# One decoder layer on one core: the stretch from the end of the recurrence to the routing of the experts

**Profile.** How to read it: one execution, slowest core, us unless ns; L and a number is a source line. 1 busy time by engine, 2 the same in 40 slices (tenths; PEclk the granted TensorE clock), 3 DMA queues, 4 the chain that set the end, 5 groups by cost and what they waited for, 6 DMA issues and landing times.

```text
span 473.9 us, 13604 instructions
## 1 busy us (share of the span) xinstructions
PE 402.7 (85%) x4701; PEld 306.7 (65%) x4701; DVE 363.5 (77%) x1553; ACT 243.4 (51%) x789; POOL 145.9 (31%) x240
## 2 busy tenths in 40 slices
PE   7999999999999999999997761699999999996000
PEld 4556776887888888888885661356776777674000
DVE  5678998888888888888886358867977898793284
ACT  1452666334343343443433253539888988861053
POOL 0056354223031120312203010241354345323384
PEclk9999999999999999999997685599999999999555
DMA  8769400201102011110200001064466545000582
GB/s 278 226 205 409 164 1 3 69 3 34 55 23 66 0 40 48 33 55 0 78 4 24 1 3 45 18 216 129 113 228 205 181 136 178 29 30 28 184 275 97
DMA packets 38238, 46.36 MB, mean 98 GB/s; under 512 B 4155, under 2 KB 32702, under 8 KB 38202
## 3 DMA queue, kind: packets, MB, share of 16 engines
q1 hardware_dynamic: 34474, 35.80, 23.4%
q0 software_dynamic: 3200, 9.40, 5.9%
q10 hardware_dynamic: 528, 0.69, 0.5%
HBM read 34.91 MB, written 11.01 MB: 97 GB/s over the span
## 4 chain that ended last, share of the span: by engine, by line
PE 60%; DVE 14%; ACT 8%; issue 8%; DMA 4%; POOL 3%; SPq 0%; ACTq 0%; POOLq 0%; DVEq 0%
PE bank L876 59%; ACT arena L788 3%; DMA wbuf<-in_w 2%; ACT arena L779 2%; DMA wbuf<-ybuf 1%; DVE kp L1743 1%; DVE vp L1723 1%; DMA bz<-in_b_rows 1%; ACT arena L818 1%; POOL rs L606 1%; PE bank L1252 1%; DVE ub L1331 1%; ACT kp L788 1%; DVE h L1342 1%; DVE mb L1333 1%
## 5 line engine op out<-in xcount | busy, mean ns | idle before, releaser
L623 ACT ACTIVATE rzb<-bank 128x32 f32<-128x32 f32 x128 | 25.4, 199 | 93.3 <-PE bank L876 93.2
L876 PE MATMUL bank<-h,whp 128*128 128x32 f16 x1143 | 59.2, 183 | 0.4 <-DVE h L1345 0.4
L876 PE MATMUL bank<-arena 128*128 128x320 f16 x384 | 54.6, 299 | 0.5 <-DVE arena L1770 0.5
L876 PE MATMUL bank<-arena,kp 128*128 128x320 f16 x384 | 54.5, 299 | 0.0
L1331 DVE TENSOR_TENSOR_SCAN ub<-rzb,bank 128x32 f32<-128x32 f32 x128 | 27.8, 218 | 28.9 <-ACT rzb L623 26.8
L626 ACT ACTIVATE nb<-ub 128x16 f32<-128x16 f32 x128 | 27.9, 218 | 42.2 <-DVE ub L1331 42.2
L876 PEld LDWEIGHTS bank<-arena 128*128 128x128 f16 x384 | 37.2, 99 | 15.0 <-DVE arena L1770 1.0
L876 PEld LDWEIGHTS bank<-arena,kp 128*128 128x128 f16 x384 | 37.3, 98 | 14.1
L876 PEld LDWEIGHTS bank<-h,whp 128*128 128x128 f16 x1143 | 40.8, 96 | 8.3 <-DVE h L1345 0.6
L876 PEld LDWEIGHTS bank<-hsb,at_w 66*64 66x64 f32 x256 | 25.1, 135 | 27.1 <-DVE hsb L1337 14.6
L577 POOL DMA_INDIRECT ybuf<-arena,six x24 | 24.1, 1006 | 59.3 <-DVE arena L1785 54.5
(11 more groups left out here) (214 smaller groups left out, 947.1 us busy)
## 6 DMA issues: line engine op xcount, KB each, us to landing
wbuf<-in_w SPq DMA_DIRECT2D x16, 1024.0 KB
ybuf<-zero POOLq DMA_DIRECT2D x8, 512.0 KB, 7.7
wbuf<-ybuf SPq DMA_DIRECT2D x16, 256.0 KB, 5.9
xin_t<-in_xT SPq DMA_DIRECT2D x16, 128.0 KB, 2.3
arena<-in_ctxT SPq DMA_DIRECT2D x4, 512.0 KB, 7.6
xfin_t<-in_xT SPq DMA_DIRECT2D x16, 128.0 KB, 2.2
xres<-in_xtok SPq DMA_DIRECT2D x16, 128.0 KB, 2.1
x_d<-x SPq DMA_DIRECT2D x8, 256.0 KB, 2.4
```

Source lines behind the costliest of these rows:

```text
L623: nc.scalar.activation(od(rzb[:]), RZ[j][:, s * 2 * B:(s + 1) * 2 * B], ACT.Sigmoid).then_inc(q["r_ready"], 1)
L876: return nc.tensor.matmul(out_, lhsT, rhs, start=start, stop=stop, skip_group_check=True)
```

**Old kernel.**

| what | us |
|---|---|
| median of 3 runs (lowest, highest) | 478.04 (474.75, 478.34) |
| the profiled execution | 475.74 |
| its span, first to last instruction | 473.9 |
| busy: PE, DVE, ACT, POOL | 402.7, 363.5, 243.4, 145.9 |
| mean granted clock of TensorE | 0.921 |

**Reference program.**

```
probs = softmax(xf @ gate_w + gate_b); topk_p, topk_i = top_k(probs, 2)
rank = cumsum(mask, axis=0); slot = where(mask & (rank <= C), rank - 1, C)
h = relu(x_pad[idx] @ w1 + b1); out = (h @ w2 + b2) * weight; final.at[idx].add(out)
```

**Modification.** It has these parts:

- In steps 14 and 15 of the last group TensorE runs 4 products each of 512 columns on zeros (`keep_clock(PE_LAST)`), 6 between the last part of mix 6 and the scores of group 7 (`PE_TURN`), and 2 between the back products of group 6 and the mix of group 7 (`PE_SPLIT`). The 24 ahead of the gathered rows become 18 (`PE_WAIT`).
- The softmax runs in three parts (tiles 0 to 11, 12 and 13, 14 and 15). The first one's `soften` stands on VectorE ahead of the norm of tile 14, and its exponential on ScalarE right behind the last gates.
- On VectorE the statistics of tile 15 stand ahead of the decay of group 6; the index searches are spread over eight calls: of 3, 1, 2, 2 and 1 tiles between the steps of group 7, of 3 tiles behind `var_2` 7, and of 2 and 2 tiles at the end.
- `rot_q` of group 7 goes from GpSimd to VectorE.
- The back products of group 7 go to TB and FB instead of QB and SC, and TensorE no longer waits for x2 of group 6 ahead of them. x2 of group 6 is written by ScalarE, behind the squares of expert 0, and its shift by VectorE; GpSimd waits for it before it overwrites the scale `rs2`.
- The product of the norm of expert 0's weights goes to bank 3 instead of 6.

Its core (the new arguments `banks` of `stats_2`, `logits`, `norm_2` and `back`, and the same calls with other names are left out):

```diff
...
 RET_DOWN = 2.0 ** -8
-PE_WARM, PE_WAIT, PE_MORE = 9, 24, 4
+PE_WARM, PE_WAIT, PE_MORE = 9, 18, 4
+PE_LAST, PE_TURN, PE_SPLIT = 4, 6, 2
 CC = {}
 _at = 0
 for _name, _w in (("ident", P), ("cosq", N), ("sinq", N), ("cosk", N), ("sink", N), ("mask", N),
...
                 iteration(g)
             rstd_1(TILES - 2)
             rstd_1(TILES - 1)
-            for h in range(HD):
-                rot_q(CHUNKS - 1, h)
             rstd_2(CHUNKS - 2)
+            pool.wait_ge(q["x2_ready"], 2 * (CHUNKS - 1) + 1)
             rstd_2(CHUNKS - 1)
             def norms(e):
...
             second()
             with act.Fori(2, CHUNKS) as g:
                 iteration(g)
+            def exponentials(part):
+                a, b = SOFT[part]
+                act.wait_ge(q["rt"], RT_EXP[part])
+                nc.scalar.activation(pe_[:, a:b, :], pe_[:, a:b, :], ACT.Exp).then_inc(q["ract"], 1)
             gates(TILES - 1, 1)
+            exponentials(0)
             ret_high(CHUNKS - 2)
             x1T_copy(CHUNKS - 1, 0)
             x1T_copy(CHUNKS - 1, 1)
...
                 nc.scalar.activation(quarter(w1p[j][0], w2p[j][0], p), quarter(w1t[j], w2t[j], p), ACT.Copy,
                                      scale=wscl[j][:, p // 2:p // 2 + 1]).then_inc(q["w_hi"], 1)
-            def exponentials(part, a, b):
-                act.wait_ge(q["rt"], RT_EXP[part])
-                nc.scalar.activation(pe_[:, a:b, :], pe_[:, a:b, :], ACT.Exp).then_inc(q["ract"], 1)
-            exponentials(0, 0, TILES - 4)
             q_high(CHUNKS - 1, 0)
             q_high(CHUNKS - 1, 1)
             x1R_copy(CHUNKS - 1)
             ret_high(CHUNKS - 1)
             act.wait_ge(q["w_late"], 80)
             squares(0, 0, 0)
-            exponentials(1, TILES - 4, TILES)
+            act.wait_ge(q["lg_ready"], 2 * (CHUNKS - 1) + 1)
+            norm_2(CHUNKS - 2, 0)
+            norm_2(CHUNKS - 2, 1)
+            exponentials(1)
+            exponentials(2)
             squares(1, 1, 0)
             def rows_high(e, j):
                 act.wait_ge(q["xtr_ready"], e + 1)
...
                 if part == 1:
                     last.then_inc(q["pv_ready"], 1)
-            def back(c):
-                for j, bk in enumerate((QB, SC)):
+            def back(c, banks=(QB, SC)):
+                for j, bk in enumerate(banks):
                     for h in range(HD):
                         if j == 0:
                             pe.wait_ge(q["res_ready"], 2 * c + 1 + h)
...
                         in_a(2 * g + 2, 0)
                     if has_next and s == 15:
                         in_b(0)
+                    if not has_next and s >= 14:
+                        keep_clock(PE_LAST)
+            def keep_clock(n, bk=NS[0]):
+                for i in range(n):
+                    mm(bk[:], ones16[:], no)
             no = zero[:].bitcast(F16)[0:3 * 32, :]
             pe.wait_ge(q["pz_ready"], 2)
...
             q_proj(c, 0)
             q_proj(c, 1)
             mix(c - 1, 1)
+            keep_clock(PE_TURN)
             scores(c, 0, True)
             scores(c, 1, True)
             back(c - 1)
+            keep_clock(PE_SPLIT, TB)
             mix(c, 0, True)
             mix(c, 1, True)
-            pe.wait_ge(q["x2_ready"], 2 * c + 1)
-            back(c)
+            back(c, (TB, FB))
             pe.wait_ge(q["rt"], RT_CUM)
             flat = [x[:].rearrange("p e k -> p (e k)") for x in (pre, msk, suf)]
...
             second()
             with dve.Fori(2, CHUNKS) as g:
                 iteration(g)
-            n, c = TILES - 1, CHUNKS - 1
-            stats_1(n - 1)
-            norm_1(n - 1, 0)
-            fuse(n, 1, 0)
-            fuse(n, 1, 1)
-            decay(c - 1)
-            stats_1(n)
-            norm_1(n, 1)
-            ret_low(c - 1)
             step = [0]
             def then(ins):
...
                 ins.then_inc(q["rt"], 1)
                 dve.wait_ge(q["rt"], step[0])
-            def soften(a, b, part):
+            def soften(part):
+                a, b = SOFT[part]
                 def bk(ap):
                     return ap.unsqueeze(2).to_broadcast([P, b - a, E])
...
                 then(nc.vector.tensor_tensor(pe_[:, t, :], lg[:, t, :], bk(mx[:, t]), ALU.subtract))
                 assert step[0] == RT_EXP[part], step[0]
-            def largest(a, b, part):
+            def largest(part):
+                a, b = SOFT[part]
                 dve.wait_ge(q["ract"], part + 1)
                 for k in range(a, b):
                     last = nc.vector.max(top[:, k, :], pe_[:, k, :])
...
                 for k in range(a, b):
                     last = nc.vector.max_index(topi[:, k, :], top[:, k, :], pe_[:, k, :])
-                then(last)
-            soften(0, TILES - 4, 0)
+                return last
+            def shift_2(c):
+                dve.wait_ge(q["rstd2"], c + 1)
+                nc.vector.scalar_tensor_tensor(nm2[:], mv2[:, :, 0], -1.0, rs2[:], ALU.mult, ALU.mult).then_inc(q["shift2"], 1)
+            def rot_q(c, h):
+                dve.wait_ge(q["qmul_ready"], 2 * c + 2)
+                op = (ALU.subtract, ALU.add)[h]
+                nc.vector.tensor_tensor(qr[:, h, :], tm[:, 2 * h, :], tm[:, 2 * h + 1, :], op).then_inc(q["qr_ready"], 1)
+            n, c = TILES - 1, CHUNKS - 1
+            stats_1(n - 1)
+            soften(0)
+            norm_1(n - 1, 0)
+            fuse(n, 1, 0)
+            fuse(n, 1, 1)
+            stats_1(n)
+            decay(c - 1)
+            norm_1(n, 1)
+            ret_low(c - 1)
+            largest(0)
+            choose(0, 3)
             rotate(c, 0)
+            choose(3, 4)
             rotate(c, 1)
+            rot_q(c, 0)
+            rot_q(c, 1)
             q_low(c)
             residual(c - 1, 0)
             residual(c - 1, 1)
+            choose(4, 6)
             decay(c, NS[0])
+            choose(6, 8)
             ret_low(c)
             stats_2(c - 1)
             var_2(c - 1)
-            largest(0, TILES - 4, 0)
-            for j in range(2):
-                logits(c - 1, j)
-                norm_2(c - 1, j)
+            choose(8, 9)
             residual(c, 0, (NS[1], RZ[1]))
             residual(c, 1, (NS[1], RZ[1]))
-            choose(0, TILES - 4)
-            stats_2(c)
+            logits(c - 1, 0)
+            logits(c - 1, 1)
+            shift_2(c - 1)
+            soften(1)
+            stats_2(c, (TB, FB))
             var_2(c)
-            logits(c, 0)
-            logits(c, 1)
-            soften(TILES - 4, TILES, 1)
-            largest(TILES - 4, TILES, 1)
-            choose(TILES - 4, TILES)
+            choose(9, 12)
+            logits(c, 0, (TB, FB))
+            logits(c, 1, (TB, FB))
+            soften(2)
+            largest(1)
+            choose(12, 14)
+            largest(2)
+            then(choose(14, 16))
             then(nc.vector.tensor_copy(topf[:], topi[:, :, 0:2]))
             for j in range(2):
                 last = nc.vector.tensor_tensor(oh[j][:], topf[:, :, j].unsqueeze(1).to_broadcast([P, E, TILES]),
...
             nc.vector.tensor_tensor(pre[:], cum[:], msk[:], ALU.subtract)
             then(nc.vector.tensor_tensor(suf[:], cum[:, :, TILES - 1:TILES].to_broadcast([P, E, TILES]), cum[:], ALU.subtract))
             assert step[0] == RT_CUM, step[0]
-            norm_2(c, 0)
-            norm_2(c, 1)
+            norm_2(c, 0, (TB, FB))
+            norm_2(c, 1, (TB, FB))
             dve.wait_ge(q["rmm"], 1)
             R = bank[0][:, 0:E * TILES].rearrange("p (e k) -> p e k", k=TILES)
...
 INIT_V, INIT_P = 8, 3
-RT_EXP = (2, 6)
-RT_CUM = 13
+SOFT = ((0, TILES - 4), (TILES - 4, TILES - 2), (TILES - 2, TILES))
+RT_EXP = (2, 5, 7)
+RT_CUM = 15
 def _constants():
...
```

More of the change, by code:

```diff
@@ L1226, in norms @@
                 mm(bank[bk][:, 384:390], ones[:], wsum2[j][:].rearrange("p w k -> p (w k)")).then_inc(q["wnsum"], 1)
-            norms(0, 0, 6)
+            norms(0, 0, 3)
             ps = bank[1]
@@ L1408, in residual, with stats_2 @@
                                                ALU.mult, ALU.add).then_inc(q["res_ready"], 1)
-            def stats_2(c):
+            def stats_2(c, banks=(QB, SC)):
                 dve.wait_ge(q["back_ready"], c + 1)
-                for i, bk in enumerate((QB, SC)):
+                for i, bk in enumerate(banks):
                     for h in range(HD):
@@ L1422, in var_2, with logits @@
                 last.then_inc(q["var2"], 1)
-            def logits(c, j):
+            def logits(c, j, banks=(QB, SC)):
                 dve.wait_ge(q["rstd2"], c + 1)
@@ L1427, in logits, with norm_2 @@
                     dve.wait_ge(q["x2_ready"], 2 * c + 2)
-                bk = (QB, SC)[j]
+                bk = banks[j]
                 nc.vector.scalar_tensor_tensor(lg[:, bass.ds(2 * c + j, 1), :].rearrange("p o e -> p (o e)"), bk[:, P:P + E], rs2[:, j:j + 1],
                                                rgbt[:], ALU.mult, ALU.add).then_inc(q["lg_ready"], 1)
```

(4 more changed lines are left out.)

2 lines of the change are left out of this document (1 added, 1 removed).

**Effect.** Change in run time: -1.3%.

The changed kernel takes **469.38 us** (median of 4 runs, 467.94 to 471.68) against 478.19 for the kernel before on the same chip (4 runs, 474.75 to 478.42): ratio 0.9871, interval 0.9835 to 0.9907. On a second chip it took 467.58 (4 runs, 466.07 to 468.38) against 476.20 (11 runs), ratio 0.9873, interval 0.9827 to 0.9919; two more executions there, 473.37 and 473.80, were in a slow state and are not compared. Between the medians that is 8.8 and 8.6 us; the forecast was 8.3 and 468.6 us. The ratios are not the quotients of these medians (0.9816 and 0.9819) and give less: 6.2 and 6.0 us, with upper ends of 7.9 and 8.2. So the change makes the kernel faster beyond doubt, by an amount that these figures leave between some 4 and 9 us.

The account below looks back on a forecast made before the run. Between recurrence and experts, 55 us at mostly half clock pass one value from engine to engine. Gains of 7.5 + 1.3 less 0.5 for lost clock terms gave 8.3: 476.9 - 8.3 = 468.6 us, range 465.1 to 474.2.

Parts of the forecast that it names:

- Step 1: Recurrence's end: eight idle products keep full clock for tile 15's closing products, 3.0 us instead of 4.8; 1.8 gained.
- Step 8: Ahead of the gathered rows' transposes: 18 idle products instead of 24; 1.3 us gained, bounds 0.6 and 2.0.
- Step 3: Group 7's transposes, mix and q products at full clock: 4.5 us instead of 6.5; 2.0 gained.
- Step 4: Rotated q to scores: q's sums on VectorE, 2.75 us instead of 3.28, idle products hidden; 0.5 gained.
- Step 5: Scores to last mix: two idle products ahead of the mix cost 0, or 0.35 us at half clock.
- Step 2: Fusing to transposes: tile 15's statistics ahead of group 6's decay on VectorE; 1.5 us gained.
- rival A: Idle products do not hold the clock, so its gains go and six end late; gain 3.8, 473.1 us; chance 0.14.
- Step 6: Last mix to last statistics: own banks for the last back product, statistics 1.4 us earlier, cover at GpSimd 0.8.
- Step 7: Logits to routing: fewer tiles in the last maximum and search, 0.45 us less and 0.15 back; 0.3 gained.
- B: GpSimd's scale for group 7 waits for ScalarE's x2 behind squares; gain only 6.3, 470.6 us; chance 0.08.
- C: Gathers or late clock rise bind the transposes, q's sums cost GpSimd's price; gain 7.0, 469.9 us; chance 0.07.
- D: Slower: with 18 idle products TensorE idles again and expert 0 starts at half clock; over 479 us; chance 0.03.

Follow-up runs that it names:

- e2: The kernel before with only the 8, 6 and 2 idle products added, its order and banks untouched; 473.37 us, ratio 0.9961 to before.
- e4: The changed kernel plus four idle products around group 0's transposes in step 7 of the recurrence's second group; 466.73 us, ratio 0.9808 to before.
- a0: The changed kernel again, nothing edited, on the second chip; 467.58 us, ratio 0.9873 to before; its profiled run took 466.07.
- e5: e4 plus more idle products late in group 1, ahead of the closing products and ahead of group 7's transposes; 465.52 us, ratio 0.9786 to before.
- e7: The changed kernel with the last back products in the old banks and group 6's x2 on VectorE again; 467.62 us, ratio 0.9812 to before.
- e3: The changed kernel with 24 idle products instead of 18 ahead of the gathered rows; 467.10 us, ratio 0.9832 to before.
- e6: The changed kernel with 12 idle products instead of 18 ahead of the gathered rows; 471.16 us, ratio 0.9873 to before.
- e11: The changed kernel without the six idle products ahead of group 7's scores and the two ahead of its mix; 466.83 us, ratio 0.9829 to before.
- e8: The changed kernel with expert 1's squares ahead of group 6's x2 on ScalarE; 473.46 us (1 run), before 475.72.
- e10: The changed kernel with the statistics of tile 15 behind the decay of group 6 again; 467.92 us (1 run).
- e9: The changed kernel with the two rotated q sums of group 7 back on GpSimd; 467.00 us (1 run).
- e1: The changed kernel without its 16 idle products between recurrence and routing, the 18 ahead of the rows kept; 470.10 us, ratio 0.9905 to before.

**Why the prediction was right.**

**Base.** I set 476.9 between the profiled execution and the median shown; the kernel before then took 478.19 and 476.20 on the two chips. The choice was worth 1.3 us and made no difference to the sign.

**Step 1 is the term that was mis-sized in the profiled execution,** in both directions. Where the level holds it is worth 2.3 us (e2, e4, a0, e5, e7: 2.62 to 2.63), not 1.8, because the four gate products take 0.50, not 0.7, and each group begins before the last one's end: in a0 the sixth, the history products, ends 2.53 behind the first. The eight products themselves cost nothing, as forecast: in a0 the gates of the last 90 steps stand 0.6 to 0.66 us behind before's, and the last two steps add 0.01. In after's execution it was worth 0.43. I had written that a level falling between 256 and 280 would prove me wrong: it fell at 260.5, so step 1 as I put it ("if they keep the level") failed there, and the sum still came out.

**The charge for it was too small.** I charged 0.5 us, one clock term lost in four executions. Ten profiled executions have the changed kernel's idle products at the closing products (after, a0, e3, e4, e6 to e11): the level was at half in them in four (after, e3, e6, e8) and at full in six. It held there in e2 as well. In e7 and e11 it fell 0.1 us into the transposes instead, in e10 behind them. Only a0, e4 and e9 kept it through the turn. In the pair, step 1 and the charge together came out 0.9 short, which step 8 (2.21 for 1.3) made good alone; step 3 (2.36 for 2.0) and steps 4 and 5 (0.2 each) did the rest. That the sum of 8.86 stands so near to 8.3 is in part luck: errors of both signs, in terms that follow the clock.

**Step 2** came out to 0.03, and e10 gives it back alone: 1.6. **Step 3** was right in its numbers and partly wrong in its reason: I had listed it under the idle products' clock, and e1 gets the same 1.13 without one. A wait of 0.93 and not 2.57 ahead of the transposes goes with it, but doesn't secure it: of the ten executions with the new order and a wait of 0.93 or 0.94, eight ran them at full and two (e7, e11) lost the level at their start. In five of the eight (after, e1, e3, e6, e8) the closing products had been at half, and the unbroken work from them to the scores had raised the level just before, in after at 267.4. So rival A was priced too high: in e1 it lost step 1 and 0.5 behind the scores, but not step 3. The Trainium skill, TensorE: Matmul & The Clock Gate, section HAM oscillation, says of a kernel with a long wait in each round that the clock drops in each wait and the next products start slow. The traces agree for the longest waits here: behind 1.78 us the closing products ran at half both times (before, e1), and with 2.57 us ahead of the transposes the level fell each time, in before and e2 in the wait, in e10 only behind the transposes. They show besides that a short wait is no safeguard: with the same idle products and a wait of 0.92 the level fell at the closing products in four executions of ten.

**Step 4**: 0.68 for 0.5; the sums take 0.38 each on VectorE, less than the 0.42 of the decay that I took as nearest. **Step 5**: nothing lost. **Step 6**: 1.32 for 1.4; the cover at GpSimd was 1.1, not 0.8, and e8 shows what it covers. **Step 7**: 0.16 for 0.3.

**Step 8**: 2.21 for 1.3, beyond my upper bound of 2.0. The bound was sound for the last rows (e6: 6.35), but the first transposes need only the first rows and may start sooner, as at 6.11 here and 4.46 in e6. What I mis-sized is the rise: I kept 15 products at half. From the length of 18 products at 0.427 and 0.216 each, the ten profiled executions with 18 had 10 (e11, 6.08 us) to 17 (e7, 7.40 us) at half, after 11. Over all executions the transposes start 6.39 us behind the begin of 18 products and 7.87 behind that of 24 (before, e2, e3), so the step is worth 1.5 on average, and the 2.21 of the pair is partly luck. The Trainium skill, TensorE: Matmul & The Clock Gate, part 1, gives 6, 11 or 14 half-rate products for one kernel, by its phase. The runs agree that it varies, with a higher top.

**Rivals.** A, as a whole, fell with e2, though in the four executions named above its part at step 1 did happen; B did not happen and is real (e8); C's late rise was not there in after but was in e7 (7.24 where after has 6.11); D's mechanism appears at 12 products, for 1 to 2 us. What I had no rival for is the 3.05 us of the recurrence. The kernel before fell nowhere in it in its one profiled execution, and neither did a0, e2, e5 and e10; that the change has no part in such falls fits a0, but one profile of before doesn't prove it.

**What to carry to other kernels.**

Where one value passes from engine to engine, first shorten the waits by order, then fill what is left: order gave 5.8 of the 6.7 us that the turn gained in after, where the idle products did not hold the closing products, and of the 8.7 in a0, where they did. Idle work is the smaller and less certain part. Before adding idle work for the clock, look at several executions of the same program; a single profile shows one outcome of a thing that falls either way. Size a block of idle products by the transfer it covers: too few and the wait comes back together with the low level.

**What the runs showed of the hardware.**

- The level can fall while TensorE is busy by the profile: in after at 66 us, with 3.51 of 4.00 us busy ahead of it (62 to 66) and 4.00 of 4.00 in it. Ahead of it stand narrow products (128x2 to 128x128), in it mostly ones of 128x256. The kernel before had the same 3.51 there and kept it. It cost 3.05 us. In six of the other profiled executions it fell between 82 and 90 us (e1, e3, e4, e6, e7, e8), in four early, at 12 to 16 us (e6, e7, e9, e11), and nowhere in the recurrence in a0, e2, e5, e10 and before. What sets it off is open; e5 has idle products at 81 and 83 us and did not fall, and neither did a0 without them.
- Runs of one kernel differ by up to 5.1 us (e3, from 465.91 at a mean granted clock of 0.940 to 470.98 at 0.927), more than half of what the whole change is worth. The kernel before spread by 2.0 on the chip of a0, by 3.7 on the first and by 5.4 on that of e3.
- Products that write zeros seem to count for the level. At the closing products it was at half in both profiled executions without them (before, e1) and at full in 8 of 12 with them (e2 and e5 among the eight); e2, with nothing else changed, is also faster in its median. And 24, 18 or 12 of them raised it in every kernel here within 7.3 us of their begin (17 at 0.427).
